# Moving the keys' finishing product within VectorE's step, from behind the row maximum to in front of the copy of transposed probabilities

## What was changed

`finish`, and with it the `permute` that follows it on SyncE's queue, works on the job of three steps ago instead of four (`job_before` in place of `job_finished`). In VectorE's step it stands behind the second `products` and in front of `pt_copy`, no longer behind `row_max`.

```diff
-        def job_finished(n, now, nxt):
-            return (n - 4) % NS, nxt if n >= 4 else now
-
...
             @block.sync
...
                 def step(n, now, nxt, prev, new, fresh):
-                    jf, tf = job_finished(n, now, nxt)
+                    jf, tf = job_before(n, now, nxt)
...
             @block.vector
...
                 def step(n, now, nxt, prev, new, fresh):
                     j, tj = job(n, now, nxt)
-                    jf, tf = job_finished(n, now, nxt)
+                    jf, tf = job_before(n, now, nxt)
...
                     if now:
                         row_max(n, now)
-                    if tf:
-                        finish(jf, tf)
                     if prev and n == 2:
                         residual(prev)
...
                     if tj:
                         products(j, 1, tj)
+                    if tf:
+                        finish(jf, tf)
                     if now:
                         pt_copy(n, now)
```

## The program it belongs to

```python
def attn_layer(x, Wqkv, qs, ksc, Wo):
    q, k, v = split(x @ Wqkv)                 # 16 heads of 64
    q = l2norm(q) * qs
    k = l2norm(k) * ksc
    q = q * cos * scale + rotate_half(q) * sin * scale
    k = k * cos * inv + rotate_half(k) * sin * inv
    out = local_attention(q, k, v)            # windows of 32, softmax over 64 keys
    return out @ Wo
for i in range(DEPTH):                        # 6
    x = attn_layer(shift_tokens(x), ...) + x
    x = ffn_layer(shift_tokens(x), ...) + x
```

## Where the time went without the edit

| | |
|---|---|
| time, median of three runs | 5420.77 us |
| the profiled execution: its own time, its span | 5434.1 us, 5432.2 us |
| PE (TensorE matmuls) busy | 4680.3 us, 86% |
| DVE (VectorE) busy | 3515.1 us, 65% |
| ACT (ScalarE) busy | 3165.4 us, 58% |
| POOL (GpSimd) busy | 2159.0 us, 40% |
| mean granted TensorE clock | 0.928 |

### Profiler output for the unedited kernel

How to read it: one execution, slowest core, us unless ns; L and a number is a source line. 1 busy time by engine, 2 the same in 40 slices (tenths; PEclk the granted TensorE clock), 3 DMA queues, 4 the chain that set the end, 5 groups by cost and what they waited for, 6 DMA issues and landing times. The chain is left out here.

```text
span 5432.2 us, 158924 instructions
## 1 busy us (share of the span) xinstructions
PE 4680.3 (86%) x63808; PEld 2733.3 (50%) x63808; DVE 3515.1 (65%) x5028; ACT 3165.4 (58%) x9549; POOL 2159.0 (40%) x1582
## 2 busy tenths in 40 slices
PE   7888888777787699999999999999999999999996
PEld 3333333322232266666666566665656666666663
DVE  5666667633333377776777777776777677777774
ACT  4444444323233277766677676776777667777774
POOL 2222222200000255555555555555555555555551
PEclk9999999877777699999999999999999999999998
DMA  1000000000000232233223332232223322332222
GB/s 46 0 0 0 0 0 0 24 0 0 0 0 0 87 95 85 88 96 92 88 85 93 99 92 85 88 103 87 86 84 103 93 88 84 92 104 87 84 87 78
DMA packets 172689, 339.86 MB, mean 63 GB/s; under 512 B 38992, under 2 KB 38992, under 8 KB 170448
## 3 DMA queue, kind: packets, MB, share of 16 engines
q1 hardware_dynamic: 171984, 330.04, 19.7%
HBM read 34.19 MB, written 6.29 MB: 7 GB/s over the span
## 5 line engine op out<-in xcount | busy, mean ns | idle before, releaser
L406 ACT ACTIVATE c_Pb<-c_S,c_nb 128x64 f32<-128x64 f32 x3072 | 918.1, 325 | 678.7 <-DVE c_nb L684 678.1
L362 POOL TENSOR_TENSOR c_F<-c_tAB 128x1024 f32<-128x1024 f32 x384 | 906.4, 2360 | 222.6 <-DVE c_tAB L665 169.2
L350 POOL TENSOR_TENSOR c_Pb<-c_Pb,c_rs 128x512 f32<-128x512 f32 x384 | 400.9, 1044 | 1341.1 <-DVE c_rs L692 1341.1
L665 DVE SCALAR_TENSOR_TENSOR c_tAB<-c_PA,c_WP,c_base 128x1024 f32<-128x1024 f32 x384 | 492.6, 1283 | 315.2 <-PE c_PA L479 313.6
L406 ACT ACTIVATION_READ_ACCUMULATOR c_Pb<-c_S,c_nb 128x1 f32 x3072 | 667.1, 217 | 0.0
L665 DVE SCALAR_TENSOR_TENSOR c_tAB<-c_PB,c_WP,c_base 128x1024 f32<-128x1024 f32 x384 | 487.4, 1269 | 52.0 <-PE c_PB L479 48.4
L354 POOL TENSOR_TENSOR c_sq<-c_sq 128x512 f32<-128x512 f32 x384 | 490.6, 1278 | 2.9 <-issue 2.3
L672 DVE SCALAR_TENSOR_TENSOR c_F<-c_PD,c_F 128x1024 f32<-128x1024 f32 x384 | 466.9, 1216 | 1.4
L698 DVE COPY c_PTs<-c_S 128x512 f32<-128x512 f32 x384 | 265.7, 692 | 307.5 <-PE c_S L539 306.9
L554 PE MATMUL c_S<-c_PTs,c_VO 64*64 64x32 f32 x13824 | 441.0, 222 | 6.5 <-issue 6.5
L514 PE MATMUL c_PB<-c_WV,xf 128*64 128x256 f32 x3072 | 426.9, 396 | 11.9 <-ACT c_sq L391 7.0
(11 more groups left out here) (247 smaller groups left out, 9578.4 us busy)
## 6 DMA issues: line engine op xcount, KB each, us to landing
c_QK<-c_F SPq DMA_DIRECT2D x1536, 128.0 KB, 2.1
c_VE<-c_VO SPq DMA_DIRECT2D x384, 128.0 KB, 2.3
c_VE<-c_VO SPq DMA_DIRECT2D x384, 96.0 KB
c_stage<-in_w_heads SPq DMA_DIRECT2D x24, 256.0 KB, 3.9
c_WT<-in_w_tails SPq DMA_DIRECT2D x6, 1024.0 KB, 5.1
a_W<-in_w_level SPq DMA_DIRECT2D x1, 3335.5 KB, 11.0
c_WT<-in_w_tails SPq DMA_DIRECT2D x6, 537.5 KB, 3.7
b_W<-in_w_level SPq DMA_DIRECT2D x1, 3133.0 KB, 10.2
```

The costliest lines, as they stand in the source:

```text
L350: nc.gpsimd.tensor_tensor(p, p, rs[:, n % 2, :].unsqueeze(2).broadcast_to([P, HS, KEYS]), ALU.mult).then_inc(*p_ready.up())
L362: nc.gpsimd.tensor_tensor(F[:, j % 2], tAB[:, j % 2, 0], tAB[:, j % 2, 1], ALU.add).then_inc(*rotated.up())
L406: e = nc.scalar.activation(Pb[:, n % 2, i, :], S[:, n % 2, r, c * KEYS:(c + 1) * KEYS], ACT.Exp, bias=nb[:, n % 2, r * PS + c:r * PS + c + ...
L665: nc.vector.scalar_tensor_tensor(out=tAB[:, kind, half], in0=bank[:, :].unsqueeze(1).broadcast_to([P, 2, SEQ]), scalar=WP[:, 2 * kind + ha ...
```

## A guess before measuring

The prediction took TensorE to bound the network part, its small gaps waiting on a loop through VectorE. Copy delays less partial repayment at the front gave 48 x 0.35 = 17 us lost, so 5438 us, range 5408 to 5485 us.

## Timing with the edit

New time over old: 1.0056, so slower.

The changed kernel takes 5458.43 us, the median of six runs (5449.21 to 5468.07); the kernel before, run beside it, 5425.35 us (5418.97 to 5439.91). The ratio is 1.0056, with a 95% interval of 1.0037 to 1.0074: 33 us slower.

What follows compares the result with a forecast made beforehand.

Steps and rivals of the forecast that it cites:

- the main step: On VectorE, the finishing product moves inside the loop, before the copy of transposed probabilities, making a net loss of 17 us.
- In the step shown: Step of the earlier trace: copy's gap 0.44 us, delay nearly 0.8 us, 0.24 us hidden, TensorE about 0.5 us late.
- The product's other operand, the inverse norms, is no obstacle: On VectorE, the inverse norms were ready at 3232.05, before the second product ended at 3232.61.
- Late in each sequence there is room: One copy has 2.18 us in front; one step waits 1.69 us for ScalarE's exponentials, absorbing delays of the steps before.
- At the front the product stands outside the loop: Behind the row maximum; removal lets the first product start earlier in VectorE's residual and scaling steps, repaying an unsized part.
- the loop: Projection, two products, reciprocal, GpSimd's normalising, transpose, probabilities' copy, value products, next projection; TensorE's small remaining gaps wait on it.
- A net loss of 0.35 us per sequence and layer: Whole kernel: copy delays less the part repaid at the front, 48 x 0.35 = 17 us.
- its strongest rival: VectorE-bound steps: 0.6 us back in two of eight, less losses, wins 12 us, near 5409 us; chance faster by over 0.2%: 0.16.

## Afterwards

### Why the prediction had the sign and not the reason

The time fell inside the range (5458 us in 5408 to 5485) on the side forecast, but the main step failed. The loss was not the one that was reasoned out: a forecast loss of 17 us that was in truth a gain of about 18 us, and a loss of about 50 us that was not thought of, happened to add up to 33 us. That is luck.

The main cause: SyncE's queue. The change gives `permute` the job whose finishing product comes at the end of VectorE's step, and SyncE, which issues the transfers that spread a finished job into QK, waits for it in order. In the turns that fetch the next layer's weights, the weight loads stand behind that wait and the issuing of eight transfers, and leave 14.75 us into the turn instead of 7.7 us. GpSimd, which splits the weights in step 1 before it normalises the probabilities, sat 46.8 us for them instead of 12.1 us; five turns grew by 7.9 us each, 39 us, with TensorE's clock lowered behind the wait (0.85 to 0.87 in step 1 and 0.70 to 0.72 in step 2, where it had been 1.00). Moving just these loads ahead of the permute brought the changed kernel from 5458.4 to 5405.5 us, below the kernel before (5421.2 us in the same set of runs). Delaying them in the old kernel alone, with nothing else touched, cost 19 us.

Point by point:

- In the step shown the copy comes nearly 0.8 us later, and TensorE starts its value products about 0.5 us late. Right in the main: the copy came 0.61 us later and the value products 0.47 us. Steps 3 and 5 of every ordinary turn grew by 0.50 and 0.51 us, and a run with the product behind the copy took both back.
- The product's other operand, the inverse norms, is no obstacle. Right: in the changed kernel the finishing product waited for them 1.7 us in all of 384.
- Late in each sequence there is room. Right and too little: steps 6 and 7 did not merely absorb the delay, they shortened by 0.23 and 0.46 us.
- At the front the product stands outside the loop, so taking it from there repays only a part. This is the term of the sum that was mis-sized: an ordinary turn gained 1.3 us in steps 2, 4, 6 and 7, more than the 1.1 us that it lost in steps 1, 3 and 5. Before, in step 2, the finishing product, the residual, the copy of V and the first product ran on VectorE without a gap. The kernel before, timeline of VectorE:

```profile
3219.24 1.21 DVE L672 SCALAR_TENSOR_TENSOR c_F<-c_PD,c_F 128x1024 f32<-128x1024 f32 x1
3220.37 1.40 DVE L709 TENSOR_TENSOR c_x1s<-c_PC,xf 64x512 f32<-64x512 f32 x2
3221.80 0.69 DVE L680 COPY c_VO<-c_PB 128x512 f32<-128x512 f32 x1
3222.53 1.28 DVE L665 SCALAR_TENSOR_TENSOR c_tAB<-c_PA,c_WP,c_base 128x1024 f32<-128x1024 f32 x1
```

and the changed kernel in the same step:

```profile
3235.14 1.40 DVE L706 TENSOR_TENSOR c_x1s<-c_PC,xf 64x512 f32<-64x512 f32 x2
3236.72 0.69 DVE L677 COPY c_VO<-c_PB 128x512 f32<-128x512 f32 x1 [0.18 <-PE c_PB L511]
3237.61 1.28 DVE L662 SCALAR_TENSOR_TENSOR c_tAB<-c_PA,c_WP,c_base 128x1024 f32<-128x1024 f32 x1 [0.19 <-PE c_PA L476]
```

  The first product starts 3.1 us after the row maximum (3237.61 less 3234.53) instead of 3.9 us (3222.53 less 3218.63), now released by TensorE, and the step is 0.61 us shorter. In step 7 the feed-forward block's gating product had stood behind the finishing product; TensorE's matmuls of the other half waited 21.4 us for it over the whole run before and 2.1 us after.
- A net loss of 0.35 us per sequence and layer, 17 us. Wrong in sign. An ordinary turn gained 0.26 us, and with the weight loads ahead of the permute in both orders the new place is 18 us faster (5405.5 us against 5423.3 us). The case that the prediction named as its strongest rival, a win of 12 us through the steps that VectorE holds, is what happens in the ordinary turns.
- What was left out altogether: the second hunk of the diff. The prediction puts a price on nothing that happens on SyncE: not on `permute`, which follows the product, and not on what stands behind it in that queue. That term alone was 39 us, and 45 us against the run with the loads moved ahead.

The Trainium skill's page "DMA: Bandwidth & Descriptors", section "Issuing engines are not separate DMA queues", says that issuing from several engines saves only the time to initiate a transfer, "which is usually small relative to the DMA itself". Here it is not so small: one issuing occupied SyncE for 0.6 us, where a permuting transfer took 2.1 us in the median from issue to landing in the kernel before, and the eight ahead of the weights held it for 6.4 us (2402.08 to 2408.49). And what cost most was neither of the two, but a wait at the queue's head, 5.5 of the 7.0 us by which the weights were asked for later. The Trainium skill's page "PSUM — Partial Sum Buffer", section "Engine vs sequencer instructions", states that GpSimd's queue is strictly first in, first out. By that rule the normalising cannot pass the splitting, and the trace agrees: normalising began at 2414.06 us, right behind the splitting that had begun 7.55 us late.

### What to carry to other kernels

When an instruction is moved, list what waits for it on every in-order queue, and then what stands behind each of those waits, in the rare turns too and not just in the steady one: a load that matters in 5 of 48 turns turned a gain of 16 to 18 us into a 33 us loss. Issue a prefetch ahead of the queue's waits, as was done here; a queue that has no waits was not tried. In the steady state, compare what an instruction delays where it goes with what it delayed where it stood; a gap in front of one copy shows only half of that sum. And before a varying step is put down to the order of instructions, read the clock that TensorE was granted in it.

### What the runs showed that was not expected

Step 6 is about 1.5 us longer in some turns than in others (10.5 or 11.1 to 12.2 us in the changed kernel, 10.7 or 11.5 to 12.6 us before). TensorE's granted clock divides the two kinds without exception: in all six traces every step 6 of the shortest length, within 0.03 us, had 1.00, and every longer one 0.78 to 0.92. Two turns of the kernel before, step 6:

```profile
2225.02:2237.20 12.18, 9.35 (x162) 5.55 (x162) 6.60 (x8) 9.48 (x26) 6.84 (x5) 0.86 0.27 77
2298.08:2308.82 10.74, 7.92 (x162) 4.90 (x162) 6.56 (x8) 9.49 (x26) 6.00 (x4) 1.00 0.31 88
```

TensorE did the same in both before they part, and idled 2.8 us for the normalising:

```profile
2233.20 1.12 PE L539 MATMUL c_S<-c,c_Pb 128*128 128x128 f32 x4 [2.83 <-POOL c_Pb L350]
...
2306.26 0.66 PE L539 MATMUL c_S<-c,c_Pb 128*128 128x128 f32 x4 [2.82 <-POOL c_Pb L350]
```

In the first turn the clock fell to half (granted clock 0.50, from 2.4 to 1.2 GHz) shortly before that idle time ended, and the four transposes took 1.12 us; in the second it stayed at 1.00, and they took 0.66 us. Why it falls in one turn and not in the next was not found. It fell in step 6 in 17 of 45 turns in the kernel before and in 18 in the changed one, so it is no part of the 33 us between them.

Issuing one transfer to DMA took SyncE 0.59 to 0.60 us, and at times 1.5 us (2407.01), so eight in a row held the queue for 4.9 us in the turn shown before and for 6.4 us after.
